# A four-layer cross-attention kernel: masked values read out by ScalarE, and the attention loop written in longer runs of one kind

## The chip, the cores and the metric

The kernel runs on one core of one Trainium2 chip. The metric is device microseconds (us) of one execution, as the median of several. The profile is of one more execution, with a span of its own. Engines are named as the profile names them: PE is TensorE (PEld its weight loads), ACT is ScalarE, DVE is VectorE, POOL is GpSimd, SP is the sync engine, which here only issues DMAs.

## The reference

Eight sequences of 56 tokens with 256 features (`x`) go through four layers. Each layer is a cross-attention and a feed-forward part, both of the form `x = x + f(layernorm(x))`; the contexts are eight of 1500 rows of 256.

```python
x = x + L0_xattn(ln(x), ctx, ids)    # windowed attention with compressed keys
x = x + L0_ffn(ln(x))                # gelu of rounded values: lookup_ffn
x = x + L1_xattn(ln(x), ctx, mask)   # masked softmax over the raw context: memory attention
x = x + L1_ffn(ln(x))                # 16 experts, top 4, and a shared one: moe_1
x = x + L2_xattn(ln(x), ctx, ctx, m) # relu features: (q' (k'^T v)) / (q' sum k')
x = x + L2_ffn(ln(x))                # rows reordered, scaled by a global maximum, float8
x = x + L3_xattn(ln(x), ctx)         # 16 heads of 128, 1500 keys, full softmax
x = x + L3_ffn(ln(x))                # 8 experts, top 2, and a shared one: moe_3
```

The L2 attention multiplies the features of each key by a mask of the context row:

```python
k_prime = relu(einsum('bhnd,fd->bhnf', k, Wkf)) * attention_mask[:, None, :, None]
kv = einsum('bhnf,bhne->bhfe', k_prime, v)
```

## The kernel before, in words

The kernel is eight stages in a row: window attention (0 to 142 us of the span), lookup_ffn (142 to 186), the memory stage (186 to 523), moe_1 (523 to 640), linear attention (640 to 689), quantised_ffn (684 to 734), full attention (734 to 1405), moe_3 (1405 to 1562). There is no scheduler. Each stage writes one straight program for each engine, and the order of the code is the order of the engine's work; engines hold each other up only with semaphores (`wait_ge`, `then_inc`). A product in full precision is made as three matmuls of rounded halves: a value is cast to its high half (`_hi`, an ACT cast), the rest is its low half (`_lo`, a DVE subtraction), and hi by hi, hi by lo and lo by hi are added up in PSUM.

**The memory stage** does the L1 attention and, on the same context, the keys, values and features of the L2 attention, context by context (8) in 6 rounds of two tiles of 125 rows each. In a round PE makes values (L1110) into PSUM bank 3 and features (L1128); DVE multiplies the values by the mask as it reads them out (`v_now`, L1348); ACT reads the features out with the relu (`c_feat`, L1229); PE sums features by values (L1151). DVE also adds up the features of all keys (`c_w_all`, L1366), and makes `t_lo` (L1268) and `k_lo` (L1337).

**lookup_ffn** waits for both of its weights before its first matmul (L872). **The linear stage** waits for all of its weights before its queries (L1446). A call of POOL's all-reduce with no use for its result stands at the end of that stage's start (L1434); the first real one is in quantised_ffn (L1673), behind the peaks of the rows that DVE makes. In quantised_ffn PE transposes the quantised hidden rows of a pair i (L1737) and then makes its down products (L1744), for i = 0 to 3.

**Full attention.** With the projections folded into the queries, a sequence's 16 heads by 56 tokens are 896 rows, 7 tiles of 128. Ahead of the steps stand 16 heads (L2021) and folds (L2031), four to a turn, each with a weight `a_w` that SP loads (L1957) and ACT and DVE split (L2178, L2283). Then come 56 steps, 7 for each context. Step n has: the transposes of the probabilities of step n (`turned`, L2095, four of 125 keys to each of 3 thirds), the mix of step n-1 with the context rows (`mix_part`, L2079, 12 matmuls to a third), the scores of step n+2 (`score_part`, L2056, 6 matmuls to a third), and the transposes of the mixed result (`turn_mixed`, L2066). ACT makes the exp (L2216) and the high halves of the probabilities (`a_p_store`, L2233); DVE their low halves (L2367), the maximum of each row (L2345) and the scaled result (`a_mixed`, L2350). The context itself is split during the steps: transposed (`a_t_hi` L2166, `a_t_lo` L2304) and in rows (`a_r_hi` L2172, `a_r_lo` L2309). Both forms are loaded by SP (L1962, L1967), but the rows of context 0 by ACT's queue (L2208). One raw buffer takes both forms, and a load of one waits for the split of the other.

PSUM banks: scores in 0 to 5 (3 to a step, by parity), transposed probabilities in 6, the mix in one half of 7 and its transposes in the other.

## Time and profile before

| | |
|---|---|
| median of 3 runs | 1564.47 us (1562.83 to 1568.16) |
| the profiled execution's own time | 1565.26 us |
| its span | 1563.9 us |
| PE busy | 1469.4 us, 94% |
| PEld busy | 1249.6 us, 80% |
| DVE busy | 1037.5 us, 66% |
| ACT busy | 721.2 us, 46% |
| POOL busy | 217.3 us, 14% |
| mean granted clock of PE | 0.978 |

Busy time is time in which an instruction of the engine ran; a matmul's end is modelled, so neighbours overlap and 94% does not say that PE is at its peak. What is worth reading is which engine's wait ends last in each stage. The granted clock has two levels, 1.2 and 2.4 GHz, shown as 0.5 and 1.0.

### The profile page before, as it was taken

How to read it: one execution, taken by the hardware profiler on the slowest of the kernel's cores; microseconds unless marked ns; L12 is line 12 of the kernel's file. 1: busy time of each engine (PE TensorE's matmuls, PEld its weight loads, DVE VectorE, ACT ScalarE, POOL GpSimd, SP SyncE). 2: the span in 40 equal slices, each digit the busy share in tenths (PEclk: the TensorE clock that was granted, in tenths of full speed). 3: DMA queues.
4: the chain of work that ended last, by engine and by line, in shares of the span. 5: the costliest groups of instructions: out<-in, count | busy, mean ns of one | idle time of the engine just before them, and what ended most of it. 6: DMA issues, size and time to landing. Idle time of an engine off the chain costs nothing.

```text
span 1563.9 us, 28243 instructions
## 1 busy us (share of the span) xinstructions
PE 1469.4 (94%) x10912; PEld 1249.6 (80%) x10912; DVE 1037.5 (66%) x1529; ACT 721.2 (46%) x1278; POOL 217.3 (14%) x220
## 2 busy tenths in 40 slices
PE   6997999999999899887899999999999999998998
PEld 3565677887877699675789999999999899797997
DVE  6674677789798766557775555555555555486775
ACT  2463355544544455323344545444444444464553
POOL 3520030004787000000000000000000000000000
PEclk9998999999999899979999999999999999998999
DMA  6213252131300333101411111111111120024441
GB/s 185 76 46 131 72 148 113 46 120 46 119 2 2 99 117 117 27 1 58 129 41 40 41 40 41 40 45 47 63 45 40 41 67 1 21 63 132 126 129 48
DMA packets 27782, 108.06 MB, mean 69 GB/s; under 512 B 5670, under 2 KB 7846, under 8 KB 23142
## 3 DMA queue, kind: packets, MB, share of 16 engines
q1 hardware_dynamic: 24068, 95.40, 18.3%
q0 software_dynamic: 2624, 7.77, 1.8%
q10 hardware_dynamic: 978, 3.31, 0.6%
q8 instruction: 82, 1.34, 0.4%
q14 instruction: 30, 0.25, 0.1%
HBM read 106.00 MB, written 0.46 MB: 68 GB/s over the span
## 4 chain that ended last, share of the span: by engine, by line
PE 75%; DVE 15%; issue 3%; ACT 3%; DMA 3%; POOL 0%; ACTq 0%; SPq 0%; DVEq 0%; POOLq 0%
PE psum L2079 14%; PE psum L2056 13%; PE psum L2536 10%; PE psum L2552 5%; PE psum L2095 4%; PE psum L1128 4%; PE psum L1110 3%; PE psum L1095 2%; DVE c_w_all L1366 2%; PE psum L1151 2%; PE psum L2144 1%; PE psum L2135 1%; PE psum L1079 1%; PE psum L2066 1%; DVE c_k_lo L1337 1%
## 5 line engine op out<-in xcount | busy, mean ns | idle before, releaser
L2079 PE MATMUL psum<-a_r_hi,a_p_store 125*128 125x256 f32 x1344 | 259.3, 278 | 3.3 <-issue 2.6
L2233 ACT CAST a_p_store<-psum 125x512 fp32r<-125x512 f32 x168 | 98.5, 586 | 288.6 <-PE psum L2095 283.7
L2079 PEld LDWEIGHTS psum<-a_r_hi,a_p_store 125*128 125x128 f32 x1344 | 215.6, 188 | 10.2 <-issue 3.2
L2367 DVE TENSOR_TENSOR a_p_store<-psum,a_p_store 125x512 fp32r<-125x512 f32 x168 | 116.1, 691 | 162.2 <-ACT a_p_store L2233 162.2
L2079 PE MATMUL psum<-a_r_lo,a_p_store 125*128 125x256 f32 x672 | 186.3, 277 | 0.0
L1229 ACT ACTIVATE c_feat<-psum 125x512 f32<-125x512 f32 x192 | 99.3, 603 | 97.7 <-PE psum L1128 95.5
L2079 PEld LDWEIGHTS psum<-a_r_lo,a_p_store 125*128 125x128 f32 x672 | 126.6, 188 | 6.2
L1366 DVE SCALAR_TENSOR_TENSOR c_w_all<-c_feat,c_mask_now,c_w_all 125x1024 f32<-125x1024 f32 x88 | 116.6, 1325 | 20.4 <-ACT c_feat L1229 17.2
L2056 PE MATMUL psum<-a_t_hi,a_q_hi 128*128 128x500 f32 x336 | 129.8, 442 | 0.1
L2345 DVE TENSOR_REDUCE a_neg_max<-psum 128x1 f32<-128x1500 f32 x56 | 96.3, 1720 | 22.5 <-DVE a_inv L2359 20.2
L1995 POOL COPY a_q_tile<-a_q_all 128x256 f32 (+1 forms) x56 | 31.1, 556 | 537.5 <-DVE a_q_lo L2321 481.6
L2056 PE MATMUL psum<-a_t_lo,a_q_hi 128*128 128x500 f32 x336 | 103.4, 389 | 0.0
L2056 PE MATMUL psum<-a_t_hi,a_q_lo 128*128 128x500 f32 x336 | 103.2, 388 | 0.0
L2095 PE MATMUL psum<-ident,a_prob 128*125 128x128 f32 x672 | 101.6, 273 | 1.7 <-DVE a_p_store L2367 1.2
L2536 PE MATMUL psum<-m_x_hi,m_w_hi 128*128 128x448 f32 x256 | 95.3, 372 | 2.1 <-DVE m_w_lo L2663 2.1
L2536 PE MATMUL psum<-m_x_lo,m_w_hi 128*128 128x448 f32 x256 | 94.5, 369 | 0.0
L2536 PE MATMUL psum<-m_x_hi,m_w_lo 128*128 128x448 f32 x256 | 94.5, 369 | 0.0
L2095 PEld LDWEIGHTS psum<-ident,a_prob 128*125 128x125 f32 x672 | 87.8, 187 | 3.6 <-issue 3.0
L2216 ACT ACTIVATE a_prob<-psum,a_neg_max 128x1500 f32<-128x1500 f32 x56 | 85.2, 1521 | 6.0 <-DVE a_neg_max L2345 6.0
L2669 DVE TENSOR_TENSOR m_prod<-m_gate_silu,psum 128x448 f32<-128x448 f32 x64 | 39.8, 621 | 64.0 <-ACT m_gate_silu L2620 64.0
L2056 PEld LDWEIGHTS psum<-a_t_hi,a_q_lo 128*128 128x128 f32 x336 | 63.2, 188 | 13.1
L2620 ACT ACTIVATE m_gate_silu<-psum 128x448 f32<-128x448 f32 x64 | 34.8, 544 | 81.2 <-PE psum L2536 81.2
(358 smaller groups left out, 3480.9 us busy)
## 6 DMA issues: line engine op xcount, KB each, us to landing
m_w<-in_m_pack SPq DMA_DIRECT2D x64, 448.0 KB, 3.3
c_ctx_t<-in_ctx_t SPq DMA_DIRECT2D x8, 1500.0 KB, 6.9
c_ctx_r<-in_ctx_r SPq DMA_DIRECT2D x8, 1500.0 KB
a_raw<-in_ctx_t SPq DMA_DIRECT2D x8, 1500.0 KB
a_raw<-in_ctx_r SPq DMA_DIRECT2D x7, 1500.0 KB
a_w<-in_a_w SPq DMA_DIRECT2D x32, 256.0 KB, 2.7
w_o<-in_w_o SPq DMA_DIRECT2D x1, 2048.0 KB, 15.5
f_w<-in_f_w SPq DMA_DIRECT2D x2, 1024.0 KB, 6.0
```

The source lines that it names most:

```text
L1128: ins = pe.matmul(ps[0:KP, bank_of(u, 2 * x + h), g * FH:(g + 1) * FH], k[r, g, t * KP:(t + 1) * KP], wt[r, h * FH:(h + 1) * FH], start=(y ...
L1229: act.activation(feat[:, u % 2, x, h, :], ps[0:KP, bank_of(u, 2 * x + h), :], ACT.Relu) \
L1366: dve.scalar_tensor_tensor(feat_sum[:, :, :], feat[:, u % 2, x, :, :], mask_now[:, t + x:t + x + 1], feat_sum[:, :, :], ALU.mult, ALU.add) ...
L2056: ins = pe.matmul(ps[:, 3 * (x % 2) + k, 0:KN], q[:, x % 2, c, :], t[:, b, c, k * KN:(k + 1) * KN], start=(m == 0), stop=(m == len(product ...
L2079: ins = pe.matmul(ps[:, 7, 0:D], p[:, t, :], v[:, t, :], start=(t == 0 and m == 0), stop=(t == KT - 1 and m == 2))
L2095: ins = pe.transpose(ps[0:KP, 6, y * P:(y + 1) * P], prob[:, x % 2, t * KP:(t + 1) * KP], core.ident[:, :])
L2216: act.activation(prob[:, x % 2, :].rearrange("p (k n) -> p k n", k=3), ps[:, 3 * (x % 2):3 * (x % 2) + 3, 0:KN], ACT.Exp, bias=neg_max[:, ...
L2233: act.copy(p_hi[:, 4 * u:4 * u + 4, :].rearrange("p t n -> p (t n)"), ps[0:KP, 6, :]).then_inc(p_hi_ready, 1)
L2345: dve.tensor_reduce(neg_max[:, x % 2:x % 2 + 1], ps[:, 3 * (x % 2):3 * (x % 2) + 3, 0:KN], AXIS.XY, ALU.max, negate=True).then_inc(maxed, 1)
L2367: dve.tensor_tensor(p_lo[:, p4, :].rearrange("p t n -> p (t n)"), ps[0:KP, 6, :], p_hi[:, p4, :].rearrange("p t n -> p (t n)").bitcast(F32 ...
L2536: ins = pe.matmul(packed(ps[:, 2 + 2 * k + s % 2, 0:TOK]), wt[:, s, at], tok(xt, c), start=(c == 0 and m == 0), stop=(c == DC - 1 and m == 2))
L2552: ins = pe.matmul(ps[:, c, 0:TOK], wt[:, s, at], h[:, s % 2, :], start=(first and m == 0), stop=(last and m == 2))
```

## The change

1. In the memory stage the masking of the values goes from DVE (one instruction of 512 columns in each round) to ACT, which reads each tile out with the mask column as its scale (two of 256 columns), ahead of its feature copies of the same round.
2. In the attention steps all 12 transposes of the probabilities come first and go to the three score banks of their own step, whose scores have been used; then the transposes of the mixed result of step n-2, the three thirds of mix, the three thirds of scores. A third of scores now waits for the low halves of the probabilities that its bank held. The mix alternates between banks 6 and 7. The row splits on ACT stand behind the three casts, and those of DVE move likewise.
3. At the entry of the full attention SP loads context 0 in four quarters, each behind a weight of the second turn; it is split in the last turn instead of the first. The rows of context 0 are loaded by SP behind the last weight.
4. quantised_ffn's transposes of i+1 stand ahead of the down products of i. The all-reduce with no use for its result is moved from the linear stage into quantised_ffn, directly ahead of the first real one. The peaks of two of the four row groups are made in the linear stage.
5. lookup_ffn's and the linear stage's first matmuls wait for the first weight (and the queries' bias) alone.
6. 14 matmuls with no use for their result stand behind the last output of the full attention (`keep_busy`).

```diff
@@ memory stage, ACT: rounds(b); DVE loses the same work
                     act.wait_ge(sum_mm, Z + (ROUNDS + 1) * b + u - 1)
+                    act.wait_ge(v_mm, Z + ROUNDS * b + u + 1)
+                    for x in range(2):
+                        ins = act.activation(v_now[:, u % 2, x, :, :].rearrange("p h e -> p (h e)"),
+                                             ps[0:KP, 3, x * D:(x + 1) * D], ACT.Identity,
+                                             scale=mask2[:, b, 2 * u + x:2 * u + x + 1])
+                    ins.then_inc(v_sb, 1)
...
-                    dve.wait_ge(v_mm, Z + ROUNDS * b + u + 1)
-                    dve.wait_ge(sum_mm, Z + (ROUNDS + 1) * b + u - 1)
-                    dve.tensor_tensor(v_now[:, u % 2, :, :, :],
-                                      ps[0:KP, 3, :].rearrange("p (x h e) -> p x h e", x=2, h=HP),
-                                      mask_now[:, t:t + 2].unsqueeze(2).unsqueeze(3)
-                                      .to_broadcast([KP, 2, HP, VW]), ALU.mult).then_inc(v_sb, 1)
@@ lookup_ffn, PE
-            pe.wait_ge(w_in, 2 * DMA)
+            pe.wait_ge(w1_in, DMA)
...
+            pe.wait_ge(w2_in, DMA)
@@ linear stage, PE
-            pe.wait_ge(w_in, n_in)
+            pe.wait_ge(wq_in, 2 * DMA)
...
+            pe.wait_ge(w_in, n_in)
@@ linear stage, DVE, behind row_stats(1)
+                if a:
+                    dve.wait_ge(core.ln_rows, PAIRS * (k_ln + 1) + 2)
+                    link(dve.tensor_reduce(core.row_peak[:, 0:2], core.xn_rows[:, 0:2, :], AXIS.X, ALU.max,
+                                           apply_absolute_value=True))
@@ quantised_ffn, POOL
+            link(pool.memset(first_call[:, 0:1], 0.0))
             core.ln_pool(pool, k_ln)
+            link(pool.partition_all_reduce(first_call[:, 1:2], first_call[:, 0:1], P, REDUCE.max))
+            core.pool_n = link.n
             pool.wait_ge(peak_known, 1)
@@ quantised_ffn, PE
+            turn_hid(0)
+            for i in range(PAIRS):
+                if i + 1 < PAIRS:
+                    turn_hid(i + 1)
                 pe.wait_ge(hid_cols_ready, 2 * (i + 1))
@@ full attention, SP
-            context_turned(0)
...
+            for s in range(WS):
+                sp.wait_ge(w_lo_ready, Z + s + 1)
+                weights(WS + s, s)
+                part = slice(s % 2 * LK // 2, (s % 2 + 1) * LK // 2)
+                sp.dma_start(raw_t[:, s // 2, part], dram["ctx_t"][0][:, s // 2, part]).then_inc(first_in, DMA)
+            with sp.Fori(2, turns) as i:
                 next_weights(i)
+            context_rows(0)
@@ full attention, PE
+                pe.wait_ge(p_lo_ready, Z + 3 * (n - 2) + k + 1)
...
+            def turn_probs(n, x):
+
+                pe.wait_ge(exped, Z + n + 1)
+                for u in range(3):
+                    for y in range(4):
+                        t = 4 * u + y
+                        ins = pe.transpose(ps[0:KP, 3 * (x % 2) + u, y * P:(y + 1) * P],
+                                           prob[:, x % 2, t * KP:(t + 1) * KP], core.ident[:, :])
+                    ins.then_inc(turned, 1)
...
+                    turn_probs(n, x)
+                    if not (first and x < 2):
+                        turn_mixed(n - 2, x - 2)
+                    if not (first and x == 0):
+                        for u in range(3):
                             mix_part(n - 1, i, x - 1, u)
...
+            core.keep_busy(pe, 14)
```

How the instructions stand on the engines is shown at three places. The first is PE in one attention step. Before, from the transposes of one third to those of the next, and the beginning of the third with turn_mixed; `ident,a_prob` is a transpose of probabilities, `a_mixed` one of the mixed result, `a_r_` with `a_p_store` the mix, `a_t_` with `a_q_` the scores:

```order
L2095 MATMUL psum<-ident,a_prob 125x128 x4
L2056 MATMUL psum<-a_t_hi,a_q_hi 128x500
L2066 MATMUL psum<-ident,a_mixed 128x128 x2
L2056 MATMUL psum<-a_t_hi,a_q_hi 128x500
L2056 MATMUL psum<-a_t_lo,a_q_hi 128x500 x2
L2056 MATMUL psum<-a_t_hi,a_q_lo 128x500 x2
L2079 MATMUL psum<-a_r_hi,a_p_store 128x256
```

The same place now, the head of a step:

```order
L2072 MATMUL psum<-a_t_hi,a_q_hi 128x500 x2
L2072 MATMUL psum<-a_t_lo,a_q_hi 128x500 x2
L2072 MATMUL psum<-a_t_hi,a_q_lo 128x500 x2
L2105 MATMUL psum<-ident,a_prob 125x128 x12
L2082 MATMUL psum<-ident,a_mixed 128x128 x2
L2095 MATMUL psum<-a_r_hi,a_p_store 128x256
L2095 MATMUL psum<-a_r_lo,a_p_store 128x256
```

The transposes of three thirds have become one run of 12, turn_mixed has moved out of the scores to a place behind them, and mix and scores follow as runs of 36 and 18.

The second place is SP's queue at the entry of the full attention. Before, behind the first turn's four weights:

```order
L1957 DMA a_w<-in_a_w 128x512 x4
L1962 DMA a_raw<-in_ctx_t 128x3000
L1976 UNCONDITIONAL_BRANCH
L1976 ISA
L1957 ISA
L1957 DMA a_w<-in_a_w 128x512
```

Now, from the same weights on:

```order
L1969 DMA a_w<-in_a_w 128x512 x5
L1991 DMA a_raw<-in_ctx_t 128x750
L1969 DMA a_w<-in_a_w 128x512
L1991 DMA a_raw<-in_ctx_t 128x750
...
L1992 COMPARE_AND_BRANCH
L1979 DMA a_raw<-in_ctx_r 125x3072
L1995 UNCONDITIONAL_BRANCH
```

The one load of the turned context has become four of a quarter each, and the load of its rows, which before stood on ACT's queue, has moved to SP's, behind the loop over the weights.

The third place is ACT in the memory stage, from the start of a context's rounds:

```order
L1229 ACTIVATE c_v_now<-psum,c_mask 125x256 x2
L1237 ACTIVATE c_feat<-psum 125x512 x4
L1229 ACTIVATE c_v_now<-psum,c_mask 125x256 x2
L1237 ACTIVATE c_feat<-psum 125x512 x4
L1229 ACTIVATE c_v_now<-psum,c_mask 125x256 x2
```

Before, the feature copies of the rounds followed one another with nothing between them; now two reads of values stand ahead of each four.

## Rows read from the trace of the kernel before

**Rows 1.** The page's chain that ended last: share of the span by engine, by line.

```profile
PE 75%; DVE 15%; issue 3%; ACT 3%; DMA 3%; POOL 0%; ACTq 0%; SPq 0%; DVEq 0%; POOLq 0%
PE psum L2079 14%; PE psum L2056 13%; PE psum L2536 10%; PE psum L2552 5%; PE psum L2095 4%; PE psum L1128 4%; PE psum L1110 3%; PE psum L1095 2%; DVE c_w_all L1366 2%; PE psum L1151 2%; PE psum L2144 1%; PE psum L2135 1%; PE psum L1079 1%; PE psum L2066 1%; DVE c_k_lo L1337 1%
```

**Rows 2.** The chain in an attention step: start us, us, what.

```profile
810.56 0.44 PE psum L2095 x4
811.00 1.35 PE psum L2056 x6
812.35 1.38 PE psum L2079 x12
...
817.57 0.35 PE psum L2066 x2
```

**Rows 3.** Stretches: bounds, length, busy of each engine, PEclk, DMA share, GB/s.

```profile
817.50:1336.30 518.80, 515.03 (x3537) 468.84 (x3536) 289.20 (x398) 242.92 (x399) 25.61 (x49) 1.00 0.12 42
843.70:857.50 13.80, 13.80 (x96) 12.48 (x95) 6.19 (x10) 5.37 (x10) 0.80 (x2) 1.00 0.28 112
1409.00:1419.00 10.00, 9.33 (x34) 8.20 (x35) 8.02 (x16) 6.34 (x9) 0.46 (x1) 0.50 0.68 239
```

**Rows 4.** Timeline of one step: start, us, engine, line, idle before with releaser.

```profile
900.34 0.59 ACT L2233 CAST a_p_store<-psum 125x512 fp32r<-125x512 f32 x1 [1.24 <-PE psum L2095]
900.82 1.53 ACT L2216 ACTIVATE a_prob<-psum,a_neg_max 128x1500 f32<-128x1500 f32 x1
...
900.96 0.69 DVE L2367 TENSOR_TENSOR a_p_store<-psum,a_p_store 125x512 fp32r<-125x512 f32 x1 [0.66 <-ACT a_p_store L2233]
```

**Rows 5.** The chain at the entry of the full attention.

```profile
755.95 10.32 DMA a_w<-in_a_w
...
786.85 1.22 PE psum L2021 x6
788.07 1.22 PE psum L2031 x6
...
794.38 3.89 DVE a_r_lo L2309 x3
798.27 1.64 DVE a_neg_max L2345
```

**Rows 6.** Lines of 817.5 to 1336.3: count, busy us, mean ns, idle before.

```profile
L2304 DVE TENSOR_TENSOR a_t_lo<-a_raw,a_t_hi 128x1500 fp32r<-128x1500 f32 x14 | 24.0, 1711 | 0.0
...
L2223 ACT COPY a_q_all<-psum 128x256 f32<-128x256 f32 x24 | 9.0, 374 | 0.9 <-PE psum L2066 0.9
```

**Rows 7.** Lines of the memory stage, 186 to 523.

```profile
L1229 ACT ACTIVATE c_feat<-psum 125x512 f32<-125x512 f32 x192 | 99.3, 603 | 97.7 <-PE psum L1128 95.5 <-DVE c_w_all L1366 2.2
...
L1348 DVE TENSOR_TENSOR c_v_now<-psum,c_mask_now 125x512 f32<-125x512 f32 x48 | 32.8, 684 | 1.0 <-PE psum L1110 0.8
```

**Rows 8.** Waits in 190 to 523: total us, times, longest us.

```profile
PEld psum L1110 <- DVE c_v_now L1348: 5.0, 12, 0.9
...
PE psum L1095 <- DVE c_t_lo L1268: 1.7, 1, 1.7
...
PE psum L1110 <- DVE c_v_now L1348: 1.7, 4, 0.6
```

**Rows 9.** Timeline at the smaller edits, in order of time.

```profile
149.94 1.08 PE L872 MATMUL psum<-xn_cols,f_w 128*128 128x448 f32 x1 [3.26 <-DMA f_w<-in_f_w]
...
655.29 3.67 PE L1446 MATMUL psum<-xn_cols,l_w_q 128*128 128x512 f32 x8 [1.65 <-DMA b_o<-in_l_b_o]
...
692.48 0.38 POOL L1673 PARTITION_ALL_REDUCE q_all_peak<-q_all_peak  x1 [5.95 <-issue]
...
727.48 0.89 DVE L1860 TENSOR_TENSOR q_hid<-q_hid,q_unit 128x704 f32<-128x704 f32 x1
...
734.18 0.88 DVE L1866 SCALAR_TENSOR_TENSOR x_rows<-psum,q_hid_scale,x_rows 128x256 f32<-128x256 f32 x2 [2.02 <-PE psum L1744]
...
1413.74 1.83 DVE L2663 TENSOR_TENSOR m_w_lo<-m_w,m_w_hi 128x768 fp32r<-128x768 f32 x2
```

More of the change, by code:

```diff
@@ L1422, in _ @@
             sp.wait_ge(*core.freed)
+            sp.dma_start(w_q[:, :, :], dram["l_w_q"]).then_inc(wq_in, DMA)
+            sp.dma_start(b_q[:, :], dram["l_b_q"]).then_inc(wq_in, DMA)
             for dst, src in loads:
@@ L1483, in _ @@
             core.ln_scalar(act, k_ln)
-            act.wait_ge(w_in, n_in)
+            act.wait_ge(wq_in, 2 * DMA)
             for g in range(2):
@@ L1730, in _, with turn_hid @@
             core.keep_busy(pe, 22)
-            for i in range(PAIRS):
+            def turn_hid(i):
                 pe.wait_ge(hid_quant, i + 1)
@@ L2042, in _, with score_part @@
             fold(H - 1, WS - 1)
-            def score_part(n, turn, x, k, between=None):
+            def score_part(n, turn, x, k):
                 b = x // RT
@@ L2086, in attention @@
                     n = i * 2 * RT + x
[L2087 to L2101 removed]
+                    turn_probs(n, x)
[3 more added lines that the diff above has]
+                        for u in range(3):
+                            mix_part(n - 1, i, x - 1, u)
+                    for k in range(3):
                         if x < 2 * RT - 2:
[L2103 removed]
+                            score_part(n + 2, i, x + 2, k)
                         elif not last:
[L2105 to L2107 removed]
+                            score_part(n + 2, i + 1, x + 2 - 2 * RT, k)
                 if last:
+                    turn_mixed(n - 1, x - 1)
                     for u in range(3):
@@ L2162, in split_turned @@
             def split_turned(b, s, c):
-                act.wait_ge(raw_in, DMA * (2 * b + 1))
+                if isinstance(b, int) and b == 0:
+                    act.wait_ge(first_in, DMA * WS)
+                else:
+                    act.wait_ge(raw_in, DMA * 2 * b)
                 act.wait_ge(score_mm, Z + RT * (b - 1))
@@ L2198, in turn @@
                     queries(n, s)
-                    if first and s < DC:
+                    if last and s < 2:
                         split_turned(0, 0, s)
-                    if last and s < 2:
                         split_queries(s, s)
@@ L2233, in attention @@
                         act.copy(p_hi[:, 4 * u:4 * u + 4, :].rearrange("p t n -> p (t n)"),
-                                 ps[0:KP, 6, :]).then_inc(p_hi_ready, 1)
-                        if u == 2 and not (first and x == 0):
-                            keep_mixed(i, x - 1, n - 1)
+                                 ps[0:KP, 3 * (x % 2) + u, :]).then_inc(p_hi_ready, 1)
+                        if u == 2 and not (first and x < 2):
+                            keep_mixed(i, x - 2, n - 2)
                         if u == 0 and not (last and x == 2 * RT - 1):
@@ L2240, in attention @@
                             split_queries(n + 3, x + 3)
-                        if r == 0 and not (first and x == 0):
+                    if r == 0 and not (first and x == 0):
+                        for u in range(3):
                             split_rows(2 * i + b, u)
@@ L2331, in turn @@
                         split_weights(n + 2, (s + 2) % WS)
-                    if first and s < DC:
+                    if last and s < 2:
                         split_turned(0, 0, s)
-                    if last and s < 2:
                         split_queries(s, s)
@@ L2361, in attention @@
                         row_max(n + 1, x + 1)
+                    if r == 1 and not (first and x == 1):
+                        split_rows(2 * i + b, 2)
                     for u in range(3):
@@ L2371, in attention @@
                             split_queries(n + 3, x + 3)
-                        if r == 0 and u < 2 and not (first and x == 0):
-                            split_rows(2 * i + b, u)
-                        if r == 1 and u == 0 and not (first and x == 1):
-                            split_rows(2 * i + b, 2)
                         if r in (3, 4) and u == 0 and not (last and b == 1):
                             split_turned(2 * i + b + 1, 1 - b, r - 3)
+                    if r == 0 and not (first and x == 0):
+                        for u in range(2):
+                            split_rows(2 * i + b, u)
                 if last:
```

83 lines of the change are left out of this document (27 added, 56 removed).

## The prediction, as written before the changed kernel ran

> **What bounds the kernel now.** I read three views in turn. The chain that ended last shows TensorE on most of it, and the attention of the last layer as its largest line [rows 1]; the reader is to see that a gain must shorten TensorE's own sequence or a wait inside it. The chain cut to one attention step, with the grouped line of 52 steps, shows what a step is made of [rows 2, 3]. The waits and timelines of the other stages show who is late where the diff touches them [rows 4 to 9]. The sum is made against the profiled execution, 1565.26 us; the median shown is 1564.47, so 0.8 is taken off at the end.
>
> **Attention steps.** Before, each third of a step is 4 transposes 0.44, 6 score products 1.35, 12 mix products 1.38, and the third third has turn_mixed in it for 0.35, of which two transposes at 0.44 / 4 are 0.22 and the rest is a wait for VectorE's scaled result [rows 2]. That is 3 x 3.17 + 0.35 = 9.86; 52 steps took 518.80, 9.98 each with TensorE 515.03 busy [rows 3]. The new order makes the changes of kind rarer: 12 transposes at once, 36 mix products at once, 18 score products at once. At 0.11 a transpose (0.44 / 4), 0.114 a mix product (1.38 / 12 less the 0.01 that each change of kind adds) and 0.225 a score product (1.35 / 6), a step is 12 x 0.11 + 2 x 0.12 + 36 x 0.114 + 18 x 0.225 = 9.71. Against 9.86 to 9.98 that is 0.15 to 0.27 less; I take 0.23, 52 x 0.23 = -11.9. The ends are 0 and -14. The last steps, which have no scores to hide behind, no longer hand over between transposes, casts and mix in turn; by three handovers of ScalarE's cast and VectorE's p_lo (0.59 + 0.69 us [rows 4]) of which I count two thirds, -2.6 (0 to -4).
>
> Does a new wait eat that? From a step's start: transposes end at 1.3, turn_mixed 1.65, mix of the first third 3.05. Only now may ScalarE cast p_hi of this step (the place is read until then): cast, exp 1.53, cast, q_hi (a small cast), and the third cast, ending near 6.9 to 7.1; VectorE's p_lo of the third at 7.9 [rows 4]. The score products for the third bank (they overwrite the transposes) stand at 1.65 + 3 x 1.39 + 2 x 1.35 = 8.4. Slack 0.46; where t_lo (1.71 [rows 6]) is on VectorE between, some 0.2. The wait is therefore hidden, but barely; behind it on TensorE stand the last score products and the next step's transposes, so any lateness is paid in full.
>
> **Entry of the attention.** Before, the first heads waited for the 1.5 MB context and later 10.32 us for a weight behind two context loads [rows 5]. After, the context comes in quarters between the weights and its casts stand in the last turn. A head costs 1.22 + 1.22 = 2.44 [rows 5]; 16 from 742.6 with the last turn's two t_lo (1.71 each) end the folds near 785 instead of 793, and the scores of steps 0 and 1 (2 x 4.05) near 793.5. But the row load, on ScalarE's queue before, now stands on SP's behind all weights and both t_lo. The last turn begins near 742.6 + 12 x 2.44 = 771.9; two heads (4.9), two t_lo (3.4) and the work queued between them (about 1.2) put its issue at 781.4; the same load of context 1 took the stretch from 843.7 to 857.5, 13.8 us at 112 GB/s with a DMA share of 0.28 [rows 3]. It lands near 795.1. ScalarE's three row casts and VectorE's three r_lo (3.89) and then row_max 1.64 [rows 5] stand ahead of exp(0): row_max ends at 800.0 where it ended at 799.9 before, exp at 803.2 against 801.4. So the 8 us won by the folds are waited away, +1.8, and TensorE is idle for about 10 us, in which its clock can fall as it did in the stretch from 1409 [rows 3]: +2.5 (0 to 3.2). The first step alone begins with 12 transposes: +0.6. Sum +4.9, ends 0 and +8.
>
> For the load's length, what decides is the row: 5 of 16 engines' worth (0.28). The Trainium skill, "DMA: Bandwidth & Descriptors", section "Why a DMA increments its semaphore by 16 and not by 1", says that a transfer goes to the largest count up to 16 that divides its slowest dimensions, which for 125 partitions is 5; by that rule the trace agrees. The same page's fit (section "Anatomy of one DMA") of 2.0 us plus bytes over 436e3 would give an estimate of 5.5 us, by which the rows would land at 786.9 and the time come out as in rival B; the measured row is against it.
>
> **Memory attention.** 48 rounds; VectorE's masking of the values (684 ns each) goes, and ScalarE gets two 256-column reads from PSUM a round; ScalarE's copy of 256 columns takes 374 ns [rows 6], of 500 to 512 columns 603 [rows 7]: 0.65 to 0.8 a round, 31 to 38 us in all, put into ScalarE's 97.7 us idle there, of which 95.5 are waits for TensorE's features [rows 7]. What TensorE loses now: value products waiting for v_now in 12 + 4 places, 5.0 us on the load side and 1.7 on the matmul side, of which the matmul side plus the part of the loads that shows beside it is 2.7, and 1.7 for t_lo behind VectorE [rows 8]; with VectorE 33 us lighter, its k_lo is less late too (about 2.5 in four places). I take -5.5, ends -2.7 and -7.5, below nothing if ScalarE then delays features (rival C). It has 0.1 to 0.3 us to spare a round: values end about 0.2 after it may begin, and the first feature product pair needs 0.8.
>
> **Small parts.** Lookup: first matmul at 149.94 waits for both weights, 3.26 idle [rows 9]; its columns were ready near 147.3, as I read it from TensorE's last transposes and ScalarE's copy of them, so at most -2.6; VectorE's rounding then paces: -2.0 (0 to -2.6). Linear: waits 1.65 for the last bias [rows 9]: -1.0 (0 to -1.6). The POOL all-reduce: the one at 692.48 stood 5.95 idle with its issue in it [rows 9], and the warming call now stands straight ahead of it, a second 0.35 to 0.4 of work on the chain; if the 5.95 begins earlier it gains up to 2.1. I take +0.6 (-2.1 to +1.0); VectorE's shorter peak hides behind POOL. turn_hid one ahead: the last hid leaves VectorE at 728.37 and x_rows starts at 734.18 [rows 9]; the transposes of 3 (0.88) no longer stand behind the down matmuls of 2, but these follow, 1.84 + 1.84 after 729.25: -1.35 (0 to -1.5). keep_busy(14) at the attention's end fills about 3.0 of TensorE's gap; then come 10.00 us at clock 0.50 [rows 3]. Up to 1414.6 VectorE's m_w_lo paces [rows 9], which at full clock starts little earlier (0.3); of the remaining 4.4 us half comes back, 2.2: -2.5 (-0.5 to -5).
>
> The Trainium skill, "TensorE: Matmul & The Clock Gate", section "HAM oscillation — how this bites in real kernels", prices throttled time at 1 - 1.2/2.4 of itself, an estimate of 5.1 us for 10.2. It supposes that TensorE is what is waited for; the row of m_w_lo says that for the first half it is not.
>
> **Sum.** -11.9 - 2.6 + 4.9 - 5.5 - 2.0 - 1.0 + 0.6 - 1.35 - 2.5 = -21.4; 1565.3 - 21.4 - 0.8 = 1543.
>
> **Rivals.**
> A, slower. The cast chain becomes the bound of all 56 steps. Its place is the score products of the third bank, its price 56 us for each microsecond by which p_lo comes later than the slack. To pass the old time it must be 0.46 + 21.4 / 56 = 0.84 us later than the rows say; at 0.5 us past that slack the time is 1543 + 28 = 1571. For it: ScalarE's casts can no longer start before mix of the first third. Against it: rows 4, every piece of the chain measured.
> B, the entry is cheaper: the rows land some 8 us sooner. Then ScalarE's casts and VectorE's r_lo (3.89) end near 792, row_max near 793.4 and exp(0) near 796.6, 4.8 before the old 801.4; with +0.6 for the first step and no fall of the clock, +4.9 becomes -4: 1534. For it: little else is loaded at that time; against it the 13.8 us row.
> C, ScalarE is late for features: at 0.15 us a round 48 x 0.15 = 7.2 and the 5.5 gone: 1543 + 5.5 + 7 = 1555. For it: margins of 0.1 to 0.3; against it: 97.7 us idle in the rows.
> D, the new order saves little: changes of kind cost nothing, only the wait in turn_mixed goes, 52 x 0.08 = 4 instead of 11.9, and the tail 1: 1543 + 8 + 2 = 1553.
>
> **Chances.** Forecast 0.50, B 0.12, C 0.17, D 0.15, A 0.06. A measurement of this kernel tells about 0.3%, 4.7 us, from no change: faster is below 1559.8, and all but A and the far end of C are there: 0.92; within 0.03; slower 0.05. The range reaches to B below and to C above, 1534 to 1556.
>
> **What would show it.** Each step: score line's first matmul after mix with no idle ended by a_p_store; 52 steps of 9.7 us. Entry: row load issued near 781, TensorE idle about 10 us ahead of the first 12 transposes, clock below 1.0 behind it. Memory: no wait of the value matmuls; feature copies' idle down by 31 to 38 us and still ended by TensorE. Start of the last stage: clock 1.0. Wrong would be steps above 9.9 us, a row load issued before 770, or an idle time of the matmuls on c_feat above 5 us.

## The result, and the profile of the changed kernel

| | before | changed |
|---|---|---|
| median | 1565.64 us (1562.83 to 1568.16, 4 runs) | 1546.55 us (1544.74 to 1547.36, 4 runs) |
| profiled execution, its own time | 1565.26 | 1544.74 |
| span | 1563.9 | 1543.4 |
| PE busy | 1469.4 | 1455.1 |
| DVE busy | 1037.5 | 996.0 |
| ACT busy | 721.2 | 747.0 |

The ratio is 0.9874, with a 95% interval of 0.9857 to 0.9891: 19 us (1.3%) faster, and 20.5 us between the two profiled executions. The forecast was 1543 in a range of 1534 to 1556. The median of before had four runs here and lies 1.2 us above the one that the forecast was made from. PE's share of the last chain rose from 75% to 81% (its two largest lines, L2095 and L2072, are now the mix and the scores; compare [rows 1]):

```profile
PE 81%; DVE 12%; ACT 2%; issue 2%; DMA 2%; POOL 0%; ACTq 0%; SPq 0%; DVEq 0%; POOLq 0%
PE psum L2095 15%; PE psum L2072 14%; PE psum L2555 10%; PE psum L2571 5%; PE psum L2105 5%; PE psum L1130 4%; PE psum L1112 4%; PE psum L1097 3%; PE psum L1153 3%; PE psum L2161 1%; PE psum L2152 1%; PE psum L1081 1%; DVE c_k_lo L1344 1%; PE psum L564 1%; PE psum L873 1%
```

Where the time went is read by setting the starts of the same PE matmuls in the two traces side by side (lengths of stretches, us; stretches that differ by less than 0.2 us are left out, and so is the time ahead of the first product of the window attention, 13.43 us before and 14.04 now, which no part of the change touches and which scatters by 2.7 us among kernels with the same code):

| stretch, by PE's matmuls | before | changed | difference | forecast |
|---|---|---|---|---|
| first product to lookup_ffn's first matmul, and that to the memory stage's first keys | 136.5 + 31.2 | 133.9 + 30.8 | -3.1 | -2.0 |
| memory stage | 341.7 | 338.5 | -3.3 | -5.5 |
| moe_1 and the wait for the linear stage's queries | 132.4 | 130.6 | -1.8 | -1.0 |
| linear stage, feature products to output products | 13.54 | 11.67 | -1.9 | none |
| quantised_ffn up to its hidden transposes | 43.1 | 43.4 | +0.2 | +0.6 |
| its hidden transposes and down products | 14.65 | 13.37 | -1.3 | -1.35 |
| heads and folds (to the first scores) | 50.1 | 43.1 | -7.0 | -8 |
| first scores to first transposes of probabilities | 8.5 | 18.0 | +9.5 | +9.8 |
| first step | 8.8 | 8.2 | -0.6 | +3.1 |
| 53 steps | 528.7 | 518.2 | -10.5 | -11.9 (52 steps) |
| last step and end | 18.7 | 17.9 | -0.8 | -2.6 |
| last stage, with its start | 153.8 | 153.1 | -0.7 | -2.5 |

The attention steps first. The chain of the changed kernel, start, us, what (L2105 is the run of 12 transposes, L2082 turn_mixed, L2095 the mix, L2072 the scores):

```profile
811.42 1.31 PE psum L2105 x12
812.73 0.22 PE psum L2082 x2
812.95 4.24 PE psum L2095 x36
817.19 4.05 PE psum L2072 x18
```

A step is 9.82 us here; in every second context it is 9.74, with the mix at 4.10 and the scores at 4.11. There is no other engine in the chain of this step, and from 811 to 1320 PE waits for none. 53 steps took 9.78 each, 0.20 less than the 9.98 of before. The runs of one kind did not become cheaper: transposes, mix and scores together took 3 x 3.17 = 9.51 a step before [rows 2], and take 9.60 here (1.31 + 4.24 + 4.05) and 9.52 in the other contexts. What shrank is turn_mixed, 0.35 to 0.22, and the waits around it. Of the 10.5 us that the 53 steps gained, some 5.4 are ordinary steps (9.88 against 9.78), 2.8 are the seven context starts (10.2 to 10.3 before), where the row splits on ScalarE and VectorE had held up the scaled result that turn_mixed needs, 0.4 is the first of the 53, which has no turn_mixed in the new order, and 1.9 is one step of 11.93 (10.01 now), in which PE stood 1.8 ahead of mix products without a releaser in the profile; what held it is open. The waits of PEld and PE in 800 to 1340 before:

```profile
PEld psum L2066 <- DVE a_mixed L2350: 14.1, 53, 0.6
PE psum L2066 <- DVE a_mixed L2350: 2.0, 7, 0.3
PE psum L2079 <- issue: 1.8, 1, 1.8
```

and in the changed kernel, both of them at the last step, behind the 53:

```profile
PEld psum L2082 <- DVE a_mixed L2368: 1.6, 2, 0.8
PE psum L2082 <- DVE a_mixed L2368: 1.2, 2, 0.6
```

The entry of the attention in the changed kernel, from the chain:

```profile
771.87 13.80 DMA a_raw<-in_ctx_r
785.69 1.05 ACT a_r_hi L2193
786.76 1.93 DVE a_r_lo L2328 x2
...
790.26 1.64 DVE a_neg_max L2363
```

The load of the rows takes 13.80 us, is the longest piece, and stands on the way to the first row maximum. PE sees it as one wait, and its clock falls in and behind it (low from 788.0 to 798.3). The stretches (length, busy of PE, PEld, DVE, ACT, POOL, PEclk, DMA share, GB/s):

```profile
784.20:793.20 9.00, 0.00 (x0) 0.00 (x0) 5.13 (x4) 5.49 (x5) 0.00 (x0) 0.71 0.23 67
793.30:801.50 8.20, 7.57 (x29) 6.33 (x30) 4.51 (x8) 3.98 (x9) 0.81 (x2) 0.70 0.29 124
```

and the timeline's row of PE, with the idle time and its releaser:

```profile
793.58 2.92 PE L2105 MATMUL psum<-ident,a_prob 128*125 128x128 f32 x12 [9.68 <-ACT a_prob L2233]
```

The memory stage, with its waits (total us, times, longest):

```profile
DVE c_w_all L1367 <- ACT c_feat L1237: 36.9, 39, 1.9
PE psum L1097 <- DVE c_t_lo L1276: 1.8, 1, 1.8
PEld psum L1112 <- ACT c_v_now L1229: 1.2, 1, 1.2
PE psum L1112 <- ACT c_v_now L1229: 1.0, 1, 1.0
```

and its two lines of ACT (count, busy us, mean ns, idle before):

```profile
L1237 ACT ACTIVATE c_feat<-psum 125x512 f32<-125x512 f32 x192 | 99.2, 604 | 11.6 <-PE psum L1130 9.1
L1229 ACT ACTIVATE c_v_now<-psum,c_mask 125x256 f32<-125x256 f32 x96 | 40.3, 471 | 44.1 <-PE psum L1112 44.0
```

The value products waited for v_now in 16 places before [rows 8] and in one or two now. The wait for t_lo, of which the forecast gave VectorE's lightening a part, is as long as it was: 1.8 us, once. ACT's reads cost 471 ns each, more than the 374 that the forecast took from [rows 6], and 40.3 us in all, 0.84 a round. ACT's feature copies no longer wait for PE 95 us but 9, but the reads of values ahead of them wait 44: the idle time of the two lines together went from 97.7 to 55.7 us. DVE waits for ACT 36.9 us where it was 17.2.

Last, the start of the last stage. With the 14 matmuls in the gap, the ten microseconds behind the gap still contain a fall of the clock, only later (compare [rows 3]; low for 10.2 us from 1408.8 before, for 6.8 us from 1392.2 now, and for 3.4 us more at 1409.3):

```profile
1388.70:1398.70 10.00, 8.60 (x35) 7.39 (x36) 8.41 (x17) 6.34 (x9) 0.78 (x1) 0.68 0.70 253
```

### The profile page after: what moved, and what is told of

It reads as the page before. It is cut to its first block, busy times and chain, and to the rows that moved or that the text cites. A ratio compares the mean times of both kernels' runs of the same rounds, so it can differ in the third digit from the quotient of the medians.

```text
span 1543.4 us, 28113 instructions
## 1 busy us (share of the span) xinstructions
PE 1455.1 (94%) x10926; PEld 1246.6 (81%) x10926; DVE 996.0 (65%) x1481; ACT 747.0 (48%) x1374; POOL 209.6 (14%) x220
## 4 chain that ended last, share of the span: by engine, by line
PE 81%; DVE 12%; ACT 2%; issue 2%; DMA 2%; POOL 0%; ACTq 0%; SPq 0%; DVEq 0%; POOLq 0%
PE psum L2095 15%; PE psum L2072 14%; PE psum L2555 10%; PE psum L2571 5%; PE psum L2105 5%; PE psum L1130 4%; PE psum L1112 4%; PE psum L1097 3%; PE psum L1153 3%; PE psum L2161 1%; PE psum L2152 1%; PE psum L1081 1%; DVE c_k_lo L1344 1%; PE psum L564 1%; PE psum L873 1%
## 5 line engine op out<-in xcount | busy, mean ns | idle before, releaser
L2095 PE MATMUL psum<-a_r_hi,a_p_store 125*128 125x256 f32 x1344 | 246.9, 282 | 0.0
L2095 PEld LDWEIGHTS psum<-a_r_hi,a_p_store 125*128 125x128 f32 x1344 | 208.3, 188 | 0.2 <-ACT a_q_all L2240 0.2
L2095 PE MATMUL psum<-a_r_lo,a_p_store 125*128 125x256 f32 x672 | 187.1, 278 | 0.0
L1367 DVE SCALAR_TENSOR_TENSOR c_w_all<-c_feat,c_mask_now,c_w_all 125x1024 f32<-125x1024 f32 x88 | 116.8, 1327 | 40.1 <-ACT c_feat L1237 36.9
L2095 PEld LDWEIGHTS psum<-a_r_lo,a_p_store 125*128 125x128 f32 x672 | 127.0, 189 | 0.0
L2072 PE MATMUL psum<-a_t_lo,a_q_hi 128*128 128x500 f32 x336 | 104.4, 392 | 0.0
L2072 PE MATMUL psum<-a_t_hi,a_q_hi 128*128 128x500 f32 x336 | 103.9, 390 | 0.3 <-DVE a_p_store L2387 0.3
L2072 PE MATMUL psum<-a_t_hi,a_q_lo 128*128 128x500 f32 x336 | 103.1, 388 | 0.0
L2012 POOL COPY a_q_tile<-a_q_all 128x256 f32 (+1 forms) x56 | 23.3, 417 | 538.4 <-DVE a_q_lo L2340 489.6
L2105 PEld LDWEIGHTS psum<-ident,a_prob 128*125 128x125 f32 x672 | 83.1, 190 | 14.3 <-ACT a_prob L2233 10.1
L2105 PE MATMUL psum<-ident,a_prob 128*125 128x128 f32 x672 | 83.9, 275 | 9.7 <-ACT a_prob L2233 9.7
L2072 PEld LDWEIGHTS psum<-a_t_hi,a_q_lo 128*128 128x128 f32 x336 | 63.3, 188 | 13.7
L2072 PEld LDWEIGHTS psum<-a_t_lo,a_q_hi 128*128 128x128 f32 x336 | 63.4, 189 | 12.6
```

The source lines that it names most:

```text
L1367: dve.scalar_tensor_tensor(feat_sum[:, :, :], feat[:, u % 2, x, :, :], mask_now[:, t + x:t + x + 1], feat_sum[:, :, :], ALU.mult, ALU.add) ...
L2072: ins = pe.matmul(ps[:, 3 * (x % 2) + k, 0:KN], q[:, x % 2, c, :], t[:, b, c, k * KN:(k + 1) * KN], start=(m == 0), stop=(m == len(product ...
L2095: ins = pe.matmul(ps[:, 6 + x % 2, 0:D], p[:, t, :], v[:, t, :], start=(t == 0 and m == 0), stop=(t == KT - 1 and m == 2))
L2105: ins = pe.transpose(ps[0:KP, 3 * (x % 2) + u, y * P:(y + 1) * P], prob[:, x % 2, t * KP:(t + 1) * KP], core.ident[:, :])
```

## Experiments

Each kernel is the changed one with one edit. Medians carry some 2 us of uncertainty, so small effects are read from the traces, as the length of the stretch that the edit touches; among the kernels that share the code there, those lengths repeat within 0.3 us in the 53 attention steps and the linear stage's products, 0.5 at the entry, 0.8 in the memory stage and 1.3 in heads and folds, and within 1 to 3 us at the start, in lookup_ffn, moe_1, parts of quantised_ffn and the last stage.

**1. The masking back on VectorE.**

```diff
-                        ins = act.activation(v_now[:, u % 2, x, :, :].rearrange("p h e -> p (h e)"),
...
+                    dve.tensor_tensor(v_now[:, u % 2, :, :, :],
```

> The changed kernel with the masking of the memory stage's values back on VectorE. Theory (as predicted, size corrected by the trace: the memory stage is 3.3 us shorter than before, mostly value products that no longer wait for v_now): about 3 us slower than the changed kernel, near 1549 to 1550, with the value products waiting 1.7 us on the matmul side and 5 us on the load side for VectorE again. The predicted size of 5.5 us would give 1552. Rival: ScalarE's added 30 us cost as much as VectorE's relief gives, and the 3.3 us come from elsewhere (stage entry, luck): no difference.

1547.38 us (ratio 0.9886, 0.9868 to 0.9904): by the medians no difference can be told from the changed kernel. By the traces the memory stage is 341.84 us; in all eleven other kernels with ScalarE's masking it is 338.2 to 339.0, and it was 341.7 before. So the edit is worth 3.3 us, and the waits named below are those of before:

```profile
PEld psum L1112 <- DVE c_v_now L1350: 5.0, 12, 0.9
PE psum L1097 <- DVE c_t_lo L1270: 1.7, 1, 1.7
PE psum L1112 <- DVE c_v_now L1350: 1.6, 4, 0.6
```

The t_lo wait is the same with either, and so are the waits for k_lo (PE 1.3 us before, 1.1 in the changed kernel). They never belonged to VectorE's load, so the forecast's 5.5 held about 2 us that this edit could not give. The rival, that the stage owes nothing to the edit, is out by the stage's length; the whole run's time alone would not have shown it.

**2. The old order inside the attention steps** (PE, ACT and DVE parts of the steps as before, all else changed).

> The changed kernel with the old order inside the attention steps, all else as changed. Theory: 10.5 us from 53 steps (9.98 against 9.78), 0.8 at the tail and 0.6 at the first step come back: near 1558, steps of 9.88 with 10.3 at each context's start. Rival: the steps' gain is the removed wait of turn_mixed alone, about 4 us: near 1551.

1559.24 us (ratio 0.9959, 0.9945 to 0.9972), 12.7 above the changed kernel. 53 steps took 528.45, the first step 9.31, the end 18.67. The chain reads as it did before (the last third of a step, with turn_mixed inside the scores):

```profile
880.39 0.44 PE psum L2112 x4
880.83 0.22 PE psum L2073
881.05 0.35 PE psum L2083 x2
881.40 1.13 PE psum L2073 x5
882.53 1.38 PE psum L2096 x12
```

The order is worth 10.2 us in 53 steps and 1.9 around them, as the theory had it; the rival's 4 us are out as a size. Its mechanism is not: this experiment puts the whole order back at once, so the parts are told apart by the traces alone. There turn_mixed accounts for most of the gain: it is 0.13 longer again in each step and 0.4 more at the context starts, while the other products of a step are no dearer than in the changed kernel. Two thirds of the change's whole gain are this order.

**3. Without the 14 matmuls behind the last output.**

```diff
-            core.keep_busy(pe, 14)
```

> The changed kernel without the 14 matmuls behind the last output. Predicted was 2.5 us for them; the trace of the changed kernel shows the clock falling later in the same stretch instead, and 0.7 us gained. Theory now: within 1 us of the changed kernel, 1546 to 1548, with one long stretch at clock 0.50 from TensorE's first transposes of the last stage on. Rival (as predicted): 2.5 us slower, 1549.

1546.71 us (ratio 0.9873, 0.9855 to 0.9891), no difference from the changed kernel's 1546.55. The trace has the long low stretch of [rows 3] again:

```profile
1392.60:1402.60 10.00, 9.15 (x34) 8.00 (x35) 8.23 (x17) 6.34 (x9) 0.67 (x1) 0.50 0.66 241
```

and from the end of the full attention to the end of the kernel it is 0.6 us longer. The kernels that keep the matmuls differ by 1.6 us among themselves over this length, and this one lies in their midst. So the 2.5 forecast is refuted, and what the matmuls give is 0.6 us at most, not to be told from nothing. In the changed kernel the clock at the gap stays 1.0, and falls some 3 us later, in the waits that follow.

**4. The all-reduce with no use for its result back in the linear stage.**

> The changed kernel with POOL's all-reduce that has no use for its result back in the linear stage. Theory (predicted 0.6): the first real all-reduce no longer stands behind it, and the first row transposes of quantised_ffn behind the scale start 0.7 us sooner after the stage's start. Rival: the 1.9 us that the linear stage is shorter in the changed kernel come from this call's absence there; then the linear stage is 1.9 us longer here. Against that rival stands a full clock in the changed kernel's stretch where it was 0.50 before, which may come and go by itself.

1543.11 us in one run. The linear stage's stretch is 11.67 as in the changed kernel, so the rival is out. The stretch in which the first real all-reduce lies is 12.83 us, within the 12.8 to 13.7 of the kernels that have the call ahead of it: an effect of the size of 0.3 to 0.7 us can't be settled from it. POOL's rows of the changed kernel show what became of the idle time that stood ahead of the real call in [rows 9]:

```profile
683.21 0.38 POOL L1678 PARTITION_ALL_REDUCE q_first_call<-q_first_call  x1 [6.07 <-issue]
683.69 0.35 POOL L1681 PARTITION_ALL_REDUCE q_all_peak<-q_all_peak  x1
```

It is 6.07 us ahead of whichever call comes first in the stage, and the second follows at once; the 0.48 between their starts is the price. In this experiment's trace the idle time is 5.82 us ahead of the call in the linear stage and again 5.88 ahead of the real one. So the call with no use for its result spared the real one nothing in either place; a kernel without it was not run.

**5. Rows of context 0 split behind the casts of step 0** instead of ahead of the first row maximum and the first exp.

```diff
-                    if r == 0 and not (first and x == 0):
+                    if r == 0:
...
-            for u in range(3):
-                split_rows(0, u)
             exp(0, 0)
```

(the same on DVE, with its third part in step 1)

> The changed kernel with the split of context 0's rows moved from ahead of the first exp and row maximum to behind the casts of step 0 (where every other context has it). Theory: the wait at the entry is the wait for the row load; row_max(0) then follows the scores at once, exp(0) ends about 10 us sooner, the load lands at 785.7 while step 0 runs, and step 1's mix waits for it little or not: TensorE's 9.7 us idle falls to about 3.5 and the clock stays up: 1546.5 - 6 to 10 = 1537 to 1541. Rival: the wait only moves to step 1's mix products, which need r_lo: row casts end 788.6, r_lo 790.3, and with step 1's own parts the time is 1544 or more.

1537.46 us (ratio 0.9818, 0.9794 to 0.9842), 9.1 below the changed kernel and 28 below before. First scores to first transposes is 8.10 us (18.0 in the changed kernel), step 0 is 7.80, and the load is under other work. The stretch has clock 1.0:

```profile
784.00:792.50 8.50, 6.57 (x37) 5.31 (x36) 6.63 (x9) 6.43 (x10) 0.81 (x2) 1.00 0.05 23
```

and PE's only two waits in it are for p_lo, in step 0, ahead of scores (timeline):

```profile
787.16 0.69 PE L2072 MATMUL psum<-a_t_hi,a_q_hi 128*128 128x500 f32 x2 [1.37 <-DVE a_p_store L2385]
789.31 0.72 PE L2072 MATMUL psum<-a_t_hi,a_q_hi 128*128 128x500 f32 x2 [0.56 <-DVE a_p_store L2385]
```

So the entry's wait was a matter of order: the first exp never needed the rows. The step's length, 7.80 against 8.22, also gives the price of the low clock there: 0.4 us (up to 0.7 in the other kernels that have the wait and no added copies).

**6. Each row load as 112 and 13 partitions.**

```diff
-                sp.dma_start(raw_r, dram["ctx_r"][b]).then_inc(raw_in, DMA)
+                sp.dma_start(raw_r[0:112], dram["ctx_r"][b][0:112]).then_inc(raw_in, DMA)
+                sp.dma_start(raw_r[112:KP], dram["ctx_r"][b][112:KP]).then_inc(raw_in, DMA)
...
```

> The changed kernel with each load of context rows issued as two, of 112 and of 13 partitions. Theory (rival B's mechanism): the load takes 13.8 us because 125 partitions are spread over 5 of 16 DMA engines; 112 and 13 partitions are spread over 16 and 13, so it lands 6 to 8 us sooner, near 779, and the first exp with it: 1539 to 1541, DMA share of the stretch near 0.9. Rival: the load is bound by something else (its 12288-byte rows, memory): the length stays 13.8 us and the time 1546.

1543.80 us (ratio 0.9863, 0.9838 to 0.9888). First scores to first transposes 12.91 us against 17.95: 5.0 sooner. The load in the chain:

```profile
773.47 8.36 DMA a_raw<-in_ctx_r
```

and its stretch:

```profile
773.50:781.90 8.40, 7.89 (x35) 6.54 (x36) 4.25 (x8) 0.04 (x1) 0.74 (x2) 1.00 0.68 185
```

From the first issue at 773.06 to landing are 8.8 us against 13.8, at a DMA share of 0.68 against the 0.28 of [rows 3], so it was the load's shape that held it to a third of the engines; by the rule of the Trainium skill ("DMA: Bandwidth & Descriptors", "Why a DMA increments its semaphore by 16 and not by 1") that 125 partitions go to 5 engines, the trace agrees. The load did not become three times as fast, though: a share near 0.9 was expected, and 0.68 of the engines moved 185 GB/s; why is open. The 1539 to 1541 expected were missed by 3: the rows land 5.0 us sooner, not 6 to 8, and 5.0 off the changed kernel would be 1541.6, within the scatter of these runs (1540.9 to 1545.9).

**7, 8 and 10. One, three and six more copies on ScalarE in every step**, ahead of the third cast of the probabilities, to a place that nobody reads (a 16-bit one for the six).

```diff
+                        if u == 1:
+                            for y in range(3):
+                                act.copy(spare[:, y, :], core.b_o[:, :])
```

> The changed kernel with one more ScalarE copy (128x256, to a place nobody reads) in every attention step, ahead of the third cast of the probabilities. By the trace of the changed kernel the third p_lo ends 0.56 us before TensorE needs it. Theory (TensorE bounds the steps, slack 0.4 to 0.5): the copy takes 0.3 to 0.37 us and is hidden, within 2 us of 1546.5. Rival A (the chain of casts bounds the steps): 56 x 0.3 = 17 us slower, 1563.

> As the one-copy kernel but with three such copies in each step. Theory: 0.85 to 1.0 us of delay against 0.45 of slack: each step 0.4 to 0.55 longer, 22 to 30 us in all, 1569 to 1577, with TensorE's scores waiting for p_lo. Rival: ScalarE has other room that the order gives it, no change.

> As the kernels with one and three more ScalarE copies in each step, but six (to a 16-bit place). With three, the third cast came 0.93 us later, but p_lo only 0.38, as VectorE was busy with q_lo and the scaled result until then; so ScalarE has 0.55 to spare ahead of VectorE's 0.56 ahead of TensorE. Theory: six copies shift the cast by 1.8 us, p_lo by 1.3, and each step grows by 0.7: 1546.5 + 56 x 0.7 = 1585 (1575 to 1595), so the chain does decide from 1.1 us on. Rival: no growth; then the wait for p_lo is not what the steps can be held by.

| copies | median us | ratio, interval | 53 steps | start of the third cast after that of the first | start of the third p_lo after the first cast's |
|---|---|---|---|---|---|
| 0 | 1546.55 | 0.9874 (0.9857 to 0.9891) | 518.2 | 2.75 | 3.93 |
| 1 | 1547.08 | 0.9880 (0.9852 to 0.9908) | 518.1 | 3.06 | 3.93 |
| 3 | 1550.32 | 0.9904 (0.9873 to 0.9935) | 519.2 | 3.67 | 4.31 |
| 6 | 1594.74 | 1.0177 (1.0151 to 1.0203) | 561.4 | 4.60 | 5.23 |

One copy is hidden, as expected. Three copies were expected to cost 22 to 30 us and cost 1.0 in the steps (3.8 in the median, two of whose four runs lie near 1552): I had put ScalarE's delay straight onto p_lo, but VectorE comes to p_lo late anyway. These rows of the changed kernel (ACT's third cast, then DVE's last three) show it: the cast ends at 886.35, and VectorE is in q_lo and the scaled result until 886.9.

```profile
885.74 0.61 ACT L2250 CAST a_p_store<-psum 125x512 fp32r<-125x512 f32 x1
...
886.20 0.41 DVE L2340 TENSOR_TENSOR a_q_lo<-a_q_tile,a_q_hi 128x256 fp32r<-128x256 f32 x1
886.53 0.47 DVE L2368 TENSOR_SCALAR a_mixed<-psum,a_inv 128x256 f32<-128x256 f32 x1
886.92 0.68 DVE L2387 TENSOR_TENSOR a_p_store<-psum,a_p_store 125x512 fp32r<-125x512 f32 x1
```

The score products of the third bank start at 888.2 in the same step, 0.61 after p_lo has ended. With six copies, where they do wait, they start 0.05 after it, so 0.56 is to spare here; it is 0.3 to 0.4 in the two steps of a context with t_lo on VectorE. So the chain has some 0.55 us in front of VectorE and 0.56 behind it. With six copies the third p_lo is 1.30 later than with none, 0.74 past that slack, and each step grows by 0.81 (0.7 was expected, and 1575 to 1595 for the time); now the waits are PE's:

```profile
PE psum L2073 <- DVE a_p_store L2391: 26.8, 52, 1.4
PEld psum L2073 <- DVE a_p_store L2391: 48.9, 52, 1.8
```

That kernel is 1.8% slower than before: rival A exists, with the place that the forecast named. By the two reserves it would decide from an estimated 1.1 us of delay on ScalarE, or 0.56 on VectorE; the runs bracket the first between 0.92 us (three copies) and 1.85 (six).

**9. The linear stage's queries wait for all its weights again.**

```diff
             pe.wait_ge(wq_in, 2 * DMA)
+            pe.wait_ge(w_in, n_in)
```

> The changed kernel with the linear stage's first matmul waiting for all weights of the stage again. In all six traces with the change the products of that stage (128 of 34 columns) run at clock 1.0 in 6.2 us, in the trace of before at 0.60 in 9.6 us. Theory: the wait of 1.65 us ahead of the queries is what let the clock fall later; with it back, the stretch from the first of these products to the output products is 13.5 us instead of 11.7 and the queries start 1 us later. Rival: something else in the timing ahead of the stage decides; then 11.7 stays and only the 1 us shows.

1550.13 us in one run. This was to find the 1.9 us that the forecast did not have. PE's rows of this kernel (timeline), with the wait ahead of the queries and that ahead of the 128 small products:

```profile
650.74 3.67 PE L1445 MATMUL psum<-xn_cols,l_w_q 128*128 128x512 f32 x8 [1.54 <-DMA b_o<-in_l_b_o]
658.28 9.47 PE L1459 MATMUL psum<-kv_sums,l_feat_t 128*64 128x34 f32 x128 [1.93 <-DVE l_feat_t L1503]
```

The stretch of these products here:

```profile
658.40:667.00 8.60, 8.60 (x123) 8.60 (x123) 5.40 (x18) 0.00 (x0) 0.00 (x0) 0.61 0.01 2
```

and in the changed kernel:

```profile
655.35:661.60 6.25, 6.23 (x129) 6.21 (x130) 3.99 (x14) 0.00 (x0) 0.00 (x0) 1.00 0.01 3
```

With the wait of 1.54 back, these products run at a mean clock of 0.61 and the stretch is 13.45 us; without it they run at 1.00 in 11.43 to 11.67, in all eleven kernels that have no such wait. Both have the same wait of 1.93 right ahead of the products. The loads are in the new order here too, so it is the wait that decides. Taking away a wait of 1.65 us gave 0.8 to 1 us itself and 1.8 us of clock behind it. The products alone became 3.3 us shorter (9.40 to 6.11); 1.5 of that went into waits for VectorE's `l_vals` in the transposes behind them, where PE now arrives sooner.

**11. Both edits at the entry**, 5 and 6.

> The changed kernel with both: rows of context 0 split behind step 0's casts, and every row load as 112 and 13 partitions. Theory: the late split alone leaves step 1's mix nothing to wait for (it took 7.8 us against 8.2), so the shorter load adds nothing: 1537 to 1538, as the late split alone. Rival: the load still shows behind something, and another 2 us go: 1535.

1538.53 us (ratio 0.9815, 0.9791 to 0.9839), the same as edit 5 alone within the intervals; first scores to first transposes 8.08, step 0 7.79, as with edit 5. Once nothing waits for it, a faster load gives nothing. The best version found is edit 5, 0.9818 of before.

## Why the prediction was right, and which of its steps were not

The time was in the range, 3.5 us above the forecast. The two largest terms, the attention steps and the memory stage, have the sign and the order of size that were argued, but only part of each came by the way that was argued. By its own steps:

- **Attention steps.** Forecast -11.9 for 52 steps, measured -10.5 for 53 in the trace and -10.2 by experiment 2. The sign held, and the size was 0.03 a step too large (0.23 against 0.20). The cause held in part. Of the 0.15 that its sum of pieces gave, 0.11 were turn_mixed, which measured 0.13; the other 0.04 were cheaper mix products in a longer run, and these did not come: 4.24 and 4.10 in turn against the 4.10 of the sum, with the scores 0.06 dearer where the mix is at 4.10. The 0.08 on top were taken from the mean of all steps without a reason, and what stood behind them were the context starts and one long step. So the mechanism is that of rival D, that only the wait in turn_mixed goes; D was far off because it put that at 0.08 a step, where [rows 2] has 0.35 - 0.22 = 0.13, and left out the context starts. That the forecast's size came near is in part luck.
- **The new wait on p_lo.** Forecast hidden with 0.46 us to spare; measured 0.56 (0.3 to 0.4 with t_lo between, where 0.2 was forecast), and nothing waited. What was missing is the second reserve in front of VectorE (experiment 8).
- **Tail.** -2.6 was too much, measured -0.8: the last step still hands over between casts and mix.
- **Entry.** The load of 13.8 us, its issue near the end of the last turn (at 771.8; 781.4 was forecast in the times of before, and the stage starts 10.5 us sooner now) and a wait of PE near 10 us (9.68) came as worked out. The 800.0 at which the forecast lets row_max end is by its own terms where row_max begins; the 803.2 for exp is right with that. The fit that stands beside the load in the forecast, of the Trainium skill ("DMA: Bandwidth & Descriptors", section "Anatomy of one DMA — SWDGE (gpsimd) path"), is stated for loads issued by GpSimd, and this one is SP's; 5.5 us by it, 13.8 measured. As to the terms, folds gained 7.0 for the 8 forecast, and 9.5 were given back for 9.8. The step that failed is the price of the clock and of the first step: +2.5 and +0.6 were forecast, -0.6 measured. The clock did fall (0.70), but it cost 0.4 us by experiment 5, and the old order's first step was slower, not faster (8.81 before, and 9.31 in experiment 2 at the low clock, against 7.80 and 8.22).
- **Memory stage.** Forecast -5.5, measured -3.3. The mis-sized term is what I counted of waits for t_lo and k_lo: both are as long with VectorE's masking as without it (experiment 1). t_lo stands behind ACT's cast, for which VectorE waits up to 1.8 us, and this change leaves that cast where it is. The lower end, -2.7, was the sum of the v_now waits alone and was the better estimate. Rival C did not come: ScalarE has 56 us of idle time left ahead of its two lines, and PE lost 1.0 to 1.2 us in one place only.
- **Small parts.** turn_hid -1.3 (forecast -1.35). Linear queries -1.0 (-1.0), but behind them -1.9 from the clock, which no step of the forecast had. Lookup -3.1 (-2.0): the wait ahead of its first matmul went from 3.26 to 0.68 us, which is 2.6 of it; the 0.5 behind it goes with a low stretch of the clock that lasts 6.8 us there and not 10.2, but the start scatters by up to 3 us among kernels with the same code, so the size stays open. moe_1's 0.8 lies in that scatter too. POOL +0.6: the stretch up to the scaled rows is 0.7 longer than before and scatters by 0.9 (experiment 4). keep_busy(14): -0.6 at most where -2.5 was forecast; I took the first half of the low stretch as bound by VectorE and the second as given back, but the stretch moved instead of ending. On the clock rule of the Trainium skill ("TensorE: Matmul & The Clock Gate", "HAM oscillation — how this bites in real kernels"), half of the low time as price: the products of experiment 9 have 7.5 us at the low clock, 3.7 by that rule, and measured 3.3, which agrees. Where PE waits for others the price was smaller: 1.8 us for the stretch with the waits behind these products, 0.4 in the first attention step, and 0.6 at most at the last stage's start.

The misses cancel: entry and first step 3.0, linear 1.9, lookup 1.1, moe_1 0.8 and quantised_ffn 0.4 better than forecast; memory 2.2, steps 1.4, tail 1.8, last stage 1.8 worse. The stretches of the table add up to -21.3 where the forecast's sum was -21.4. That is luck: 7 us of misses on either side met. The 3.5 us by which the median lies above the forecast come from outside the terms: the profiled execution of the changed kernel is 1.8 us below its median, where the forecast took it to be 0.8 above, and the time ahead of the first product was 0.6 longer.

## What to carry to other kernels

Before you shorten a load that an engine waits for, ask who needs it first: here a split that stood ahead of the first exp, and was needed a step later, cost 9 us, and moving three lines gave more than making the load 5 us shorter. When you add work to a chain, follow it to the engine that is last in it, for each engine on the way can hold slack of its own (0.55 and 0.56 us here). When a reordering pays, look which item lost its wait before you credit the longer runs: here the long runs cost as much as the short ones, and the gain was two transposes that no longer wait. And when a wait ahead of short matmuls goes, look at the granted clock of what follows; the wait may have cost more there than by itself.

## What the runs showed of the hardware beyond what I expected

- A wait of 1.54 to 1.65 us of TensorE, 7.5 us ahead of 128 products of 34 columns, decided between a mean clock of 0.60 and 1.00 in them; two traces with it and eleven without it agree.
- 14 matmuls in a gap kept the clock at 1.00 in the gap, and the fall came some 3 us later, in a chain of waits, at a mean of 0.68 in the ten microseconds; what that gave was 0.6 us at most.
- POOL's first all-reduce in a stage had 5.8 to 6.2 us of idle time ahead of it, in two traces also where the stage before had made one; a second call directly behind started 0.48 us after the first.
- A load of 1.5 MB to 125 partitions took 13.8 us at a DMA share of 0.28; as 112 and 13 partitions it took 8.8 us at 0.68.
- ScalarE's read of 256 columns from PSUM with a scale of its own per partition took 471 ns (125 partitions), a plain copy of 256 columns 374 ns (128 partitions).
